# Order of the MLP products, of the opening and of the last pair in an MLP-attention-MLP kernel

### What is the reference?

```python
# per sequence: x is [512, 128]; 16 heads of 64
x = x + 0.5 * ffn(layernorm(x), w_gate, w_up, w_down)
x = x + attn(layernorm(x), gamma, beta, w_qkv, w_out, b_out)
x = x + 0.5 * ffn(layernorm(x), w_gate, w_up, w_down)
# ffn(x):  (silu(x @ wg.T) * (x @ wu.T)) @ wd.T, weights int32 / 127, hidden 384
# attn(x): q, k, v = split((norm(x) * gamma + beta) @ w_qkv.T); causal softmax(q k.T / 8) v,
#          then @ w_out.T + b_out
```

### What was edited?

Opening: the gate products of both chunks, high and low parts, stand ahead of the up products of their chunk and have a semaphore of their own; the up products of a block wait for its SiLU. VectorE puts the low part of chunk 0 and the normalising of chunk 1 ahead of the cast of the up weights, and the first hidden product of chunk 1 between the addition and the statistics of chunk 0. In the first attention steps the order of values, query and key products, scores, copies and splits is another on all queues; GpSimd casts only the columns of pair 1 of the first group. Loop: the reciprocals of the row sums are taken per head, with the statistics laid out head by head. Last pair: the scores of its last step come behind the values of the pair before; their maxima stand between the reciprocals of the steps before, and their exponentials between ScalarE's copies; the SiLU table load is ahead of the copy of the first half of the last output. The second MLP's queues are rearranged and two of its dummy matmuls left out.

```diff
--- before
+++ after
             pool.tensor_tensor(chunk(xa_lo, 0), chunk(xa_f, 0), chunk(xa_hi, 0).bitcast(FP32), ALU.subtract).then_inc(first_xa_lo_ready, 1)
+            qk_weights_lo(1)
+            pool.wait_ge(wv_hi_ready, 1)
+            pool.tensor_tensor(wv_lo[:, :], wv[:, value_cols(1)], wv_hi[:, :].bitcast(FP32), ALU.subtract).then_inc(wv_lo_ready, 1)
 
             def normalise(s):
                 for h in range(2):
-                    if h == 0:
-                        pool.wait_ge(recips_ready, s + 1)
+                    pool.wait_ge(recips_ready, 2 * s + h + 1)
                     for i in range(len(tiles_of(s))):
...
             input_hi(0)
-            silu(0, 0)
-            silu(0, 1)
+            for j in range(HJ):
+                silu(0, j)
             input_hi(1)
-            silu(0, 2)
             for j in range(HJ):
                 silu(1, j)
             load_table(ACT.Exp)
+            qk_weights_hi(1)
...
             act.wait_ge(vectors_loaded, 16)
             attn_input(0)
+            early_v(0, b_o)
             early_queries(0)
-            early_v(0, b_o)
             attn_input(1)
-            exponentials(0, 0)
+            early_v(1, b_x)
             early_queries(1)
-            exponentials(0, 1)
-            early_v(2, b_o)
-            exponentials(1, 0)
-            exponentials(1, 1)
+            act.wait_ge(v_loaded[1], 16)
+            act.activation(wv_hi[:, :], wv[:, value_cols(1)], ACT.Copy).then_inc(wv_hi_ready, 1)
+            for s in range(2):
+                exponentials(s, 0)
+                exponentials(s, 1)
             act.wait_ge(early_q_done, 3)
             act.activation(q_sb[1][:, :], b_x[:, :], ACT.Copy, scale=SM_SCALE).then_inc(early_q_ready, 1)
             exponentials(2, 0)
             exponentials(2, 1)
+            early_v(2, b_o)
             early_v(3, b_x)
...
                 exponentials(3 * n + 4, 0)
                 exponentials(3 * n + 4, 1)
-                if n < LAST - 1:
-                    copy_output(n)
+                copy_output(n)
+                if n == LAST - 1:
+                    break
...
             copy_probs(3 * LAST)
-            copy_output(LAST - 1)
+            exponentials(3 * LAST + 2, 0)
             copy_probs(3 * LAST + 1)
+            exponentials(3 * LAST + 2, 1)
+            load_table(ACT.Silu)
             copy_last_output(1)
             copy_probs(3 * LAST + 2)
             copy_last_output(0)
-            load_table(ACT.Silu)
             a, b = CHUNKS, CHUNKS + 1
             copy_sum(a)
             input_hi(a)
-            silu(a, 0)
-            silu(a, 1)
+            for j in range(HJ):
+                silu(a, j)
+            input_hi(b)
             copy_sum(b)
-            input_hi(b)
-            silu(a, 2)
             for j in range(HJ):
                 silu(b, j)
...
             def hidden(m, j):
                 f, i = m // CHUNKS, chunk_of(m) * HJ + j
-                dve.wait_ge(silu_ready, HJ * m + j + 1)
+                if f == 0:
+
+                    dve.wait_ge(ups_done, HJ * m + j + 1)
+                else:
...
+            input_lo(0)
+            normed(1)
             dve.wait_ge(ffn_loaded[1], 16)
             dve.tensor_copy(wffn[:, HID:2 * HID], wffn_i[:, HID:2 * HID]).then_inc(up_weights_ready, 1)
-            input_lo(0)
-            normed(1)
-            hidden(0, 0)
-            hidden(0, 1)
             input_lo(1)
-            hidden(0, 2)
+            for j in range(HJ):
+                hidden(0, j)
             a, b = CHUNKS, CHUNKS + 1
             ffn_add(0)
+            hidden(1, 0)
             dve.wait_ge(ffn_added, 1)
-            norm(a, ATTN_EPS)
-            hidden(1, 0)
+            stats(a)
             hidden(1, 1)
+            moments(a)
+            variances(a, ATTN_EPS)
+            hidden(1, 2)
             normed(a)
-            hidden(1, 2)
             ffn_add(1)
             dve.wait_ge(ffn_added, 2)
             norm(b, ATTN_EPS)
+            normed(b)
...
                 dve.tensor_tensor(xres[:, :], b_o[:, :], xres[:, :], ALU.add).then_inc(out_added, 1)
 
             early_keys(0)
-            normed(b)
+            second_split()
+            early_keys(1)
             dve.wait_ge(mask_ready, 2)
             maxima(0, 0)
             maxima(0, 1)
-            dve.wait_ge(early_v_done, 2)
-            dve.tensor_copy(v_sb[:, 0, 1, :], b_x[:, :]).then_inc(early_v_ready[1], 1)
-            early_keys(1)
-            second_split()
-            recips(0)
             maxima(1, 0)
             maxima(1, 1)
-            maxima(2, 0)
-            maxima(2, 1)
-            recips(1)
+            recips(0, 0)
             dve.wait_ge(early_k_done, 3)
             dve.tensor_copy(k_sb[1][:, :], b_o[:, :]).then_inc(early_k_ready, 1)
-            recips(2)
+            recips(0, 1)
+            maxima(2, 0)
+            recips(1, 0)
+            maxima(2, 1)
+            recips(1, 1)
+            recips(2, 0)
+            recips(2, 1)
             for n in range(LAST):
                 for s in range(3 * n, 3 * n + 3):
                     copy_probs(s)
                 maxima(3 * n + 3, 0)
                 maxima(3 * n + 3, 1)
                 maxima(3 * n + 4, 0)
+                if n == LAST - 1:
+                    break
                 maxima(3 * n + 4, 1)
+                recips(3 * n + 3, 0)
                 maxima(3 * n + 5, 0)
-                recips(3 * n + 3)
+                recips(3 * n + 3, 1)
                 maxima(3 * n + 5, 1)
-                recips(3 * n + 4)
+                recips(3 * n + 4, 0)
+                recips(3 * n + 4, 1)
                 if n + 2 < PAIRS:
                     copy_keys(n + 2)
-                recips(3 * n + 5)
-                if n < LAST - 1:
-                    add_output(n)
+                recips(3 * n + 5, 0)
+                recips(3 * n + 5, 1)
+                add_output(n)
                 if n < VROUNDS:
                     copy_values(n)
+            recips(3 * LAST, 0)
+            maxima(3 * LAST + 1, 1)
+            recips(3 * LAST, 1)
+            recips(3 * LAST + 1, 0)
+            recips(3 * LAST + 1, 1)
+            maxima(3 * LAST + 2, 0)
+            maxima(3 * LAST + 2, 1)
             copy_probs(3 * LAST)
             copy_probs(3 * LAST + 1)
+            recips(3 * LAST + 2, 0)
+            recips(3 * LAST + 2, 1)
+            copy_probs(3 * LAST + 2)
             na, nb = 2 * CHUNKS, 2 * CHUNKS + 1
             dve.wait_ge(out_done, LAST)
             norm(na, FFN_EPS)
-            copy_probs(3 * LAST + 2)
             normed(na)
             dve.wait_ge(out_done, LAST + 1)
-            stats(nb)
+            norm(nb, FFN_EPS)
             a, b = CHUNKS, CHUNKS + 1
             input_lo(a)
-            moments(nb)
-            variances(nb, FFN_EPS)
-            hidden(a, 0)
             normed(nb)
-            hidden(a, 1)
-            hidden(a, 2)
+            for j in range(HJ):
+                hidden(a, j)
             input_lo(b)
             for j in range(HJ):
                 hidden(b, j)
...
+            def gate_up(m, part, j, x, start, stop):
                 f, c = m // CHUNKS, chunk_of(m)
...
+                w = slice((part * HJ + j) * P, (part * HJ + j + 1) * P)
+                return pe.matmul(b_gu[f][c * HJ + j][:, part * CT:(part + 1) * CT], wffn[:, w], x[:, c, :], start=start, stop=stop)
+
+            def gates(m):
                 if m == 0:
...
+                    pe.wait_ge(gate_weights_ready, 1)
+                pe.wait_ge(xT_hi_ready, m + 1)
+                for j in range(HJ):
+                    gate_up(m, 0, j, xT_hi, True, False)
+                pe.wait_ge(xT_lo_ready, m + 1)
+                for j in range(HJ):
+                    gate_up(m, 0, j, xT_lo, False, True).then_inc(gates_done, 1)
+
+            def ups(m):
+                if m == 0:
+                    pe.wait_ge(up_weights_ready, 1)
+                for j in range(HJ):
+
+                    pe.wait_ge(silu_ready, HJ * m + j + 1)
+                    gate_up(m, 1, j, xT_hi, True, False)
+                    gate_up(m, 1, j, xT_lo, False, True).then_inc(ups_done, 1)
...
-            gate_up_hi(0, 0, 0, 1, 2)
-            gate_up_hi(0, 1, 0, 1, 2)
-            gate_up_lo(0, 0, 1, 2)
+            gates(0)
             ffn_input(1)
-            down(0, 0)
-            down(0, 1)
-            gate_up_hi(1, 0, 0, 1, 2)
-            gate_up_hi(1, 1, 0, 1, 2)
-            down(0, 2)
-            gate_up_lo(1, 0, 1, 2)
-            down(1, 0)
-            down(1, 1)
+            ups(0)
+            gates(1)
+            for j in range(HJ):
+                down(0, j)
+            ups(1)
+            for j in range(HJ):
+                down(1, j)
...
             attn_input(0)
-            down(1, 2)
             warm(1, bank[3])
-            early_products(0)
+            pe.wait_ge(xa_ready, 1)
             pe.wait_ge(v_loaded[0], 16)
```

(136 more changed lines are left out.)

### What does the profiler show before the change?

The page is one execution under the profiler, slowest core; times in us unless marked ns, Lnnn a source line. Parts: engine busy times, 40 slices in busy tenths (PEclk is TensorE's granted clock), DMA queues, the critical chain, the costliest instruction groups (busy, mean ns, idle before and its releaser), DMA issues.

```text
span 112.5 us, 2686 instructions; the slowest of 8 cores (111.0 to 112.5 us)
## 1 busy us (share of the span) xinstructions
PE 101.8 (90%) x1000; PEld 73.1 (65%) x1000; DVE 75.1 (67%) x261; ACT 70.5 (63%) x204; POOL 48.7 (43%) x91
## 2 busy tenths in 40 slices
PE   5947879997799999999999999999999999997890
PEld 2326865543668677786867878688688677665690
DVE  0628467877687599569759957967977964443651
ACT  5114273759969469666956966696696596355330
POOL 4225622354987831920792292076067058012000
PEclk9999999999999999999999999999999999999999
DMA  2879910000000000000000000000000000000002
GB/s 70 187 229 229 315 66 0 3 6 0 3 0 3 6 0 0 0 6 0 0 6 0 0 0 0 9 0 0 6 0 0 9 0 0 0 6 0 0 0 93
DMA packets 2317, 3.52 MB, mean 31 GB/s; under 512 B 384, under 2 KB 1408, under 8 KB 2304
## 3 DMA queue, kind: packets, MB, share of 16 engines
q1 hardware_dynamic: 2304, 3.34, 10.5%
HBM read 3.08 MB, written 0.26 MB: 30 GB/s over the span
## 4 chain that ended last, share of the span: by engine, by line
PE 66%; ACT 11%; DVE 9%; DMA 6%; POOL 2%; issue 2%; SPq 1%; DVEq 0%
PE bank L710 14%; PE bank L761 13%; PE bank L721 8%; DMA wffn_i<-w_ffn 6%; PE bank L782 5%; PE bank L653 5%; ACT prob L347 5%; PE bank L605 5%; DVE bank L514 4%; PE bank L688 3%; PE bank L607 3%; PE bank L606 3%; PE bank L634 2%; POOL prob L274 2%; PE bank L685 2%
## 5 line engine op out<-in xcount | busy, mean ns | idle before, releaser
L274 POOL TENSOR_SCALAR prob<-prob,rrec 128x128 f32<-128x128 f32 (+2 forms) x64 | 32.7, 532 | 34.6 <-DVE rrec L520 34.6
L347 ACT ACTIVATE prob<-bank,negm 128x128 f32<-128x128 f32 (+2 forms) x64 | 32.9, 531 | 8.8 <-DVE negm L514 8.8
L514 DVE CUSTOM_DVE_ANT_0 bank<-bank,mask 128x128 f32<-128x128 f32 (+2 forms) x64 | 29.3, 520 | 2.4 <-PE bank L710 2.1
L710 PE MATMUL bank<-k,q 64*128 64x128 f32 (+3 forms) x128 | 19.7, 443 | 0.5 <-ACT pt L354 0.5
L761 PE MATMUL bank<-pt,v 128*64 128x128 f32 (+1 forms) x288 | 19.4, 287 | 0.5 <-DVE pt L525 0.5
L761 PEld LDWEIGHTS bank<-pt,v 128*64 128x64 f32 x288 | 16.2, 137 | 5.6 <-issue 3.6
L710 PEld LDWEIGHTS bank<-k,q 64*128 64x128 f32 x128 | 11.0, 186 | 6.1 <-issue 3.7
L525 DVE COPY pt<-bank 128x384 f32<-128x384 f32 (+1 forms) x24 | 13.3, 596 | 2.2 <-PE bank L721 2.0
L354 ACT ACTIVATE pt<-bank 128x384 f32<-128x384 f32 (+1 forms) x24 | 11.8, 526 | 4.4 <-PE bank L721 4.2
L721 PEld LDWEIGHTS bank<-ident,prob 64*128 64x128 f32 x320 | 11.1, 139 | 4.3 <-POOL prob L274 4.1
L347 ACT ACTIVATION_READ_ACCUMULATOR prob<-bank,negm 128x1 f32 x64 | 13.4, 209 | 0.0
(11 more groups left out here) (73 smaller groups left out, 127.5 us busy)
## 6 DMA issues: line engine op xcount, KB each, us to landing
wqk<-w_qk SPq DMA_DIRECT2D x4, 256.0 KB, 7.1
wffn_i<-w_ffn SPq DMA_DIRECT2D x3, 192.0 KB, 6.3
wv<-w_v SPq DMA_DIRECT2D x2, 256.0 KB, 7.2
wo<-w_o SPq DMA_DIRECT2D x1, 512.0 KB, 8.6
xres<-x SPq DMA_DIRECT2D x2, 128.0 KB, 2.9
out<-xres SPq DMA_DIRECT2D x2, 128.0 KB, 1.7
bout<-b_out SPq DMA_DIRECT2D x1, 128.0 KB, 8.3
vec<-vectors SPq DMA_DIRECT2D x1, 1.0 KB, 6.1
```

Of the source, the lines that this page charges most:

```text
L274: last = pool.tensor_scalar(cols, cols, stat(rrec, s, i, h), 1.0, ALU.mult, ALU.mult)
L347: last = act.activation(prob[h][:, s % SLOTS, cols], b_s[s % SLOTS][h][:, cols], ACT.Exp, bias=stat(negm, s, i, h), scale=-1.0, accum_out= ...
L514: last = dve.tensor_tensor_reduce(tile, tile, mask[:, SEQ - P * (q + 1):], scale=-1.0, scalar=-MASKED, op0=ALU.add, op1=ALU.min, accum_out ...
L710: last = pe.matmul(b_s[s % SLOTS][h][:, block_cols(s, i)], q_sb[n % 2][half(h), q * P:(q + 1) * P], k_sb[n % 2][half(h), 0:(q + 1) * P], s ...
```

### How fast was the old version?

| | before |
|---|---|
| median of the timed runs, us | 113.29 |
| profiled execution, us | 114.32 |
| its span on the slowest core, us | 112.5 |
| spans of the 8 cores, us | 111.0 to 112.5 |
| granted TensorE clock, all cores | 1.000 |
| TensorE matmul, busy | 101.8 (90%) |
| VectorE, busy | 75.1 (67%) |
| ScalarE, busy | 70.5 (63%) |
| GpSimd, busy | 48.7 (43%) |
| chain that ended last: TensorE | 66% |
| chain: ScalarE, VectorE, DMA, GpSimd | 11%, 9%, 6%, 2% |

### What did the forecast say?

Opening bound by loads and cross-engine chains, middle nearly all by TensorE, end by a cross-engine chain. Savings of 1.5 + 1.7 = 3.2 us from 113.29 give 110.1, with queue-order losses 110.3 us, range 109.0 to 112.0.

### Did it help?

| | before | after |
|---|---|---|
| median of the timed runs, us | 113.37 | 110.39 |
| lowest to highest, us | 113.27 to 114.36 | 110.30 to 110.44 |
| profiled execution / its span, us | 114.32 / 112.5 | 110.36 / 108.5 |
| spans of the 8 cores, us | 111.0 to 112.5 | 107.8 to 108.5 |

What follows compares the result with a forecast made beforehand.

Steps and rivals of the forecast that it cites:

- The sum, 3.2 us less: Whole kernel: 1.5 us from the opening plus 1.7 us from the end, of 113.29 us, giving 110.1 us.
- the two terms: Opening and end of the kernel: 1.5 us from an earlier loop start and 1.7 us less at the end.
- In sum the loop starts about 1.5 us earlier: Opening: work fills TensorE's 1.78 us wait for the up weights, later first scores take part back; loop about 1.5 us earlier.
- The first addition: Opening, chunk 0: its addition, at 13.04 us in the profile before, was put at about 11.8 us.
- The second chunk's normalising about 1.8 us earlier: Opening: normalising at 19.26 us comes about 1.8 us earlier, its hidden products no longer queued behind the first chunk's.
- The first scores came later: First attention steps: scores start later because second_split goes first, taking back part of the opening's gain; no size given.
- The two casts leave the chain: Opening: two ScalarE casts of 0.52 us each leave the chain and go into ScalarE's earlier idle time.
- A gain in the opening should survive the middle: Middle, about 38 to 88 us: nearly all TensorE, loop unchanged but for three more VectorE reciprocals a pair, so gain stays.
- The chain of GpSimd scalings starts about 1.0 us earlier: Last pair: scalings at 91.29 us, lasting 2.49 us, start about 1.0 us earlier; first head's reciprocal skips waiting for all maxima.
- The table load makes the norm about 1 us later: End: the 1.28 us load ahead of chunk 1's attention output copy makes its norm about 1 us later than possible.
- 1.7 us less at the end: End of the kernel: net saving counted from the profile's rows, 1.7 us.
- The way to the other side: Last pair held up over 2 us by late scores and maxima, opening's gain lost: 114.6 us; slower by over 1%: 0.05.

### Why the time came out near the forecast, and what was wrong in it

The kernel went from 113.37 to 110.39 us, ratio 0.9726, about 3 us. The main cause is the end of the kernel: from the loop's first scores to the last addition all eight cores need 2.2 us less. Of these, 1.2 us are the order of the second MLP's queues (from its first input's high part to the end 8.69 us before, 7.48 after, and 8.69 again with that order put back alone), and 0.9 us the order of the last pair (with it put back alone the stretch ahead of the MLP's input grew from 70.3 to 71.2 us, against 71.4 before). The opening gives 0.7 us in the median core. In times, 111.52 us was measured with the second MLP's old order alone, 111.22 with the last pair's and 111.06 with the opening's; as differences of ratios these are 1.4, 1.0 and 0.8 us, each uncertain by 0.5 to 0.8. The sum, 3.2 us, agrees with the whole within these.

- **The sum, 3.2 us less, and the forecast of 110.3 us: near the measured 110.39**, with luck in it, since the two terms were off in opposite ways.
- **"In sum the loop starts about 1.5 us earlier": this step failed in size.** It measured 0.57 us on core 0, 0.66 in the median of the cores, and 0.8 us as the old opening's price. The wait of 1.78 us on TensorE for the up weights was read on the slowest core, where the cast was at 8.41 us; on six of eight cores it was at 6.24 to 7.27 us. The first addition was to move from 13.04 to 11.8 us; on the slowest core it came at 11.76, but on core 0 it was at 11.70 already before the change, held up by the down weights' load, and stayed there. The new opening cuts the path from that cast to the loop from 21.9 to 20.3 us, but it also queues the cast behind the normalising of chunk 1, to 7.6 to 8.1 us. Against a core with a late load (8.41 us) the gain is 1.84 us, the forecast's size.
- **"The second chunk's normalising about 1.8 us earlier": on the slowest core only.** It was 2.1 us earlier there (17.14 us against 19.26) and 0.84 on core 0 (17.08 against 17.92). The first scores came later, as forecast, by 2.4 us on core 0 (20.07 against 17.68), and took back 0.27 of the 0.84 us.
- **"The two casts leave the chain": held.** Neither the cast of query and key weights nor that of the value weights on ScalarE, 0.52 us each in the chain before, is in the chain after.
- **"A gain in the opening should survive the middle": held.** From the loop's first scores to the transposes of the last but one pair, 55.24 us before and 55.22 after. Three more reciprocals a pair cost nothing, though VectorE was busy 1.5 us more in all.
- **"The chain of GpSimd scalings starts about 1.0 us earlier": held in time**, 1.15 us: 5.73 us behind those transposes before, 4.58 after. The reason given, that the first head's reciprocal no longer waits for all maxima, is about half of it: with the reciprocals per head kept and the last pair's old order put back the scalings started 0.63 us earlier, and the MLP's input only 0.15.
- **"The table load makes the norm about 1 us later": too high, and of no effect.** Put back behind the output copies, the norm's statistics started 0.34 us earlier (11.64 against 11.98 us behind the same transposes), the MLP's input 0.1 us; 110.38 against 110.39 us. The Trainium skill, ScalarE: Activation LUTs, section "What ACT_TABLE_LOAD costs", gives about 1283 ns for the load and about 1380 ns of drain with it. The trace agrees with the load (1.28 us) and shows no such drain here: the copy ahead of it ended 0.02 us before the load, the next function ran 0.01 us behind it.
- **"1.7 us less at the end": too low**, the traces show 2.2 us and the ratios 2.4. The forecast did not divide the 1.7 us; beside the 1.0 us of the scalings 0.7 are left for the rest, and the second MLP alone gave 1.2. There the second chunk's moments are now taken in the 0.54 us in which VectorE waits for the first input's high part, and its norm no longer stands behind a hidden product, 1.26 us earlier on that engine.
- **The way to the other side**, that late scores hold up the last pair by over 2 us, did not come: between 86.97 and 90.67 us the chain is TensorE alone, values, last scores and transposes with no wait between them.

What stays open: how much of the last pair's 0.9 us is each engine's, and the 0.15 us laid to the reciprocals per head, which were not tried alone. The two dummy matmuls left out of the second MLP have no share that the trace shows: the first down product started at 101.50 us with them and at 101.51 without. Whether fewer dummy matmuls at the kernel's start would shorten the opening further was not tried: on the slowest core the chain now begins with 4.88 us of them, ahead of the first input transposes.

### What carries over to other kernels?

Read a wait for a load on all cores before it is priced: the slowest core of one profile may be the one with the latest load, and a change that hides the load is then worth that on some cores and little on the rest: 1.84 us on the latest core here, 0.66 in the median. When the cores of a kernel agree in a stretch, compare the stretch and not the total: here that gave parts of 0.1 us where the times left 0.5 to 0.8 us open. Where two chunks end a kernel, look for what the last chunk's first small operations stand behind in an in-order queue: moved into a wait that the engine has anyway, they cost nothing there and shorten the end. Moving a fixed cost such as the table load from one serial chain into another gave nothing here (110.38 against 110.39 us).

### What did the runs show of the hardware?

- The same load, issued at the same place, was cast from 6.24 us on one core to 8.41 us on another of the same execution, 2.2 us apart, and only two of eight cores were that late. With the load issued three loads later the casts of the old opening came at 7.87 to 11.06 us.
- A change of ScalarE's table cost 1.28 us and its first small operation 0.20 us, with gaps of 0.01 to 0.02 us around them.
- With the later load, TensorE stood idle for 3.75 us on one core and 1.80 on another, and its granted clock was 0.50 (1.2 GHz) from 11 to 17 us on the one and from 10 to 12 on the other; idle times of 1.78 and 2.04 us on cores of two other executions were followed by a clock of 1.00.
